# Scores of two heads from separate projections on 64 rows each, and v's low part taken on TensorE and ScalarE

### What is the reference?

```python
def _mha(x, Wq, Wk, Wv, Wr, lnw, lnb, H, no):        # H = 2, no = 64
    q, k, v = (heads(Wq), heads(Wk), heads(Wv))       # x W^T, split in heads
    att = softmax(einsum('bhfd,bhgd->bhfg', q, k) / sqrt(no))
    o = einsum('bhfg,bhgd->bhfd', att, v)
    o = relu(o + x Wr^T)
    return layernorm(o) * lnw + lnb
h = x                                                 # 512 x 40 x 64
for l in range(3): h = _mha(h, ...)                   # widths 64, 128, 128 in; 128 out
return sigmoid(h.reshape(512, -1) @ Wf.T + bf)
```

### What was edited?

In layers 1 and 2 the queries and the keys are projected (y_ps's first half holds the queries of both heads, the second half the keys), each with a weight scaled by the square root of 64. The queries' parts go straight to q_hi and q_lo. The scores are taken head by head, with 64 rows (the head's own) and 40 columns per matmul, each head into a PSUM bank of its own, instead of 128 rows and 80 columns for both. The transposed input moves into y_ps. From unit 6 on v's low part is made by TensorE (it subtracts v_hi in PSUM) and copied by ScalarE; before, VectorE did it for all units but the last two. Layer 0 is as it was.

```diff
+QK_SCALE = W_SCALE ** 0.5
-        s_ps, xt_ps = pb("s_ps"), pb("xt_ps")
-        w_ps = xt_ps
+        s_ps = pb("s_ps", H)
+        xt_ps = y_ps
+        w_ps = s_ps[:, 512:1024]
+        def pe_subtracts_v(k):
+            return k >= 6
 # ScalarE
-                for buf, q in ((x0, q_hi),) if layer(k) == 0 else ((x_hi, q_hi), (x_lo, q_lo)):
-                    ins = act.activation(q_columns(q, k), by_sample(x_columns(buf, k), tiles(k) * SPT), ACT.Copy)
+                act.activation(q_columns(q_hi, k), by_sample(x_columns(x0, k), tiles(k) * SPT), ACT.Copy).then_inc(q_done, 1)
 # copy_y_hi
+                if layer(k) > 0 and h == 0:
+                    act.wait_ge(scores_ready, k - PAD_BUFS + 1)
+                    act.activation(q_columns(q_hi, k), by_sample(y_ps[:, 0:cols], tiles(k) * SPT), ACT.Copy).then_inc(y_hi_copied, 1)
+                    return
             def slot(k):
                 copy_v_hi(k - 2)
-                spread(k + 1)
+                if pe_subtracts_v(k - 2):
+                    copy_pe_v_lo(k - 2)
 # VectorE, copy_y_lo
+                if layer(k) > 0 and first == 0:
+                    dve.tensor_tensor(q_columns(q_lo, k), by_sample(y_ps[:, 0:cols], tiles(k) * SPT), q_columns(q_hi, k),
+                                      ALU.subtract).then_inc(y_lo_copied, 1)
+                    return
             def slot(k):
-                copy_v_lo(k - 2)
+                if not pe_subtracts_v(k - 2):
+                    copy_v_lo(k - 2)
             def end():
-                copy_v_lo(14)
...
-                copy_v_lo(15)
 # TensorE
-            def scores_weights(l):
-                pe.wait_ge(qk_copied, l)
...
             def transpose_input(k):
                 pe.wait_ge(normed_done, k - STREAMS + 1)
-                if k == STREAMS:
-                    pe.wait_ge(a_lo_done, LAYERS)
+                pe.wait_ge(y_lo_copied, H * k if k == STREAMS else H * (k - 1) + 1)
 # scores, layers 1 and 2
-                            x_h, x_l = q_window(q_hi, k, n), q_window(q_lo, k, n)
-                            parts = ((x_h, hi), (x_h, lo), (x_l, hi))
-                        for m, (xs, y) in enumerate(parts):
-                            ins = pe.matmul(s_ps[:, t * H * F:(t + 1) * H * F], xs, y,
-                                            start=(s == 0 and m == 0), stop=(s == SPT - 1 and m == len(parts) - 1))
+                        for m, (q, y) in enumerate(((q_hi, y_hi), (q_hi, y_lo), (q_lo, y_hi))):
+                            for h in range(H):
+                                rows = slice(h * HD, (h + 1) * HD)
+                                at = h * 512 + t * F
+                                ins = pe.matmul(s_ps[:, at:at + F], q_window(q, k, n, rows), y[rows, 1, keys],
+                                                start=(s == 0 and m == 0), stop=(s == SPT - 1 and m == 2))
             def slot(k):
                 scores(k)
+                if pe_subtracts_v(k - 2):
+                    subtract_v_high(k - 2)
```

More of the change, by code:

```diff
@@ L73, in build @@
         affine = sb("affine", [D, LAYERS - 1, D])
-        w_qk = sb("w_qk", [D, 2, D])
         a_hi = sb("a_hi", [D, LAYERS, H, D], f16)
@@ L152, in build @@
         affine_built = sem("affine_built")
-        qk_copied = sem("qk_copied")
         layer_weights_ready = sem("layer_weights_ready")
@@ L186, in build @@
         v_low_ready = sem("v_low_ready")
-        end_v_lo_copied = sem("end_v_lo_copied")
+        pe_v_lo_copied = sem("pe_v_lo_copied")
         dots_padded = sem("dots_padded")
@@ L241, in dve_dots, with v_place, v_lows_to @@
             return tiles(k) if k == UNITS - 1 else 2
+        def pe_subtracts_v(k):
+            return k >= 6
+        def v_place(k):
+            return {UNITS - 2: UNITS, UNITS - 1: UNITS - 1}.get(k, k + 1)
+        def v_lows_to(k):
+            return v_place(k) - 6
         def x_lo_wait(engine, k):
@@ L261, in q_columns, with q_window, scores_view, maxima_view @@
             return buf[:, k % PAD_BUFS, PAD:PAD + n * P].rearrange("p (n w) -> p n w", w=P)[:, :, 0:F]
-        def q_window(buf, k, n):
+        def q_window(buf, k, n, rows=slice(0, D)):
             at = PAD + n * P - n % SPT * F
-            return buf[:, k % PAD_BUFS, at:at + WIDE]
+            return buf[rows, k % PAD_BUFS, at:at + WIDE]
+        def scores_view(k):
+            nt = tiles(k)
+            if layer(k) == 0:
+                return s_ps[0:P, 0:nt * H * F].rearrange("p (a f) -> p a f", f=F)
+            return s_ps[0:P, :].rearrange("p (h c) -> p h c", h=H)[:, :, 0:nt * F].rearrange("p h (t f) -> p h t f", f=F)
+        def maxima_view(k):
+            th = tiles(k) * H
+            return smax[:, 0:th] if layer(k) == 0 else smax[:, 0:th].rearrange("p (h t) -> p h t", h=H)
         def by_sample(ap, n):
@@ L503, in spread @@
                     act.wait_ge(q_hi_zeroed, 1)
-                if k == STREAMS:
-                    act.wait_ge(q_lo_zeroed, PAD_BUFS)
                 if exists(k - PAD_BUFS):
@@ L508, in spread @@
                 x_lo_wait(act, k)
-                for buf, q in ((x0, q_hi),) if layer(k) == 0 else ((x_hi, q_hi), (x_lo, q_lo)):
-                    ins = act.activation(q_columns(q, k), by_sample(x_columns(buf, k), tiles(k) * SPT), ACT.Copy)
-                ins.then_inc(q_done, 1)
+                act.activation(q_columns(q_hi, k), by_sample(x_columns(x0, k), tiles(k) * SPT), ACT.Copy).then_inc(q_done, 1)
             def a_high(l):
-                act.wait_ge(a_ready, H * (l + 1))
-                act.activation(a_hi[:, l, :, :], a_view(l), ACT.Copy, scale=W_SCALE).then_inc(a_hi_done, 1)
+                if l == 0:
+                    act.wait_ge(a_ready, H)
+                else:
+                    act.wait_ge(layer_weights_ready, l)
+                act.activation(a_hi[:, l, :, :], a_view(l), ACT.Copy, scale=W_SCALE if l == 0 else QK_SCALE).then_inc(a_hi_done, 1)
             def vr_weights_high(l):
@@ L523, in vr_weights_high @@
                 act.activation(vr_hi[:, l, :], source, ACT.Copy, scale=W_SCALE).then_inc(vr_hi_done, 1)
-            def copy_qk(l):
-                act.wait_ge(layer_weights_ready, l)
-                act.activation(w_qk[:].rearrange("p n d -> p (n d)"), w_ps[:, 0:2 * D], ACT.Copy).then_inc(qk_copied, 1)
             def copy_y_hi(k, h):
@@ L553, in copy_v_hi, with copy_pe_v_lo @@
                     .then_inc(v_hi_copied, 1)
-            def copy_end_v_lo(k):
-                act.wait_ge(v_low_ready, UNITS - k)
+            def copy_pe_v_lo(k):
+                act.wait_ge(v_low_ready, v_lows_to(k))
                 act.activation(v_lo[:, k % V_BUFS, 0:tiles(k), :], vr_view(0, k), ACT.Copy, scale=1.0 / P_SCALE)\
-                    .then_inc(end_v_lo_copied, 1)
+                    .then_inc(pe_v_lo_copied, 1)
             def copy_pt_hi(k, half):
@@ L618, in begin @@
                 copy_x_hi(3)
-                copy_qk(1)
+                a_high(1)
                 vr_weights_high(1)
@@ L629, in begin @@
                 copy_pt_hi(0, 1)
-                a_high(1)
                 spread(3)
@@ L641, in begin @@
                 copy_pt_hi(1, 1)
-                copy_qk(2)
+                a_high(2)
                 vr_weights_high(2)
@@ L657, in begin @@
                 copy_y_hi(5, 0)
-                a_high(2)
                 add_eps(1)
@@ L669, in begin @@
                 copy_v_hi(3)
-                spread(6)
                 copy_y_hi(6, 0)
@@ L698, in end @@
                 copy_v_hi(14)
+                copy_pe_v_lo(14)
                 sum_weighed(12)
-                spread(17)
                 copy_y_hi(17, 0)
@@ L709, in end @@
                 copy_v_hi(15)
+                copy_pe_v_lo(15)
                 sum_weighed(13)
@@ L718, in end @@
                 copy_v_hi(16)
-                copy_end_v_lo(17)
-                copy_end_v_lo(16)
+                copy_pe_v_lo(17)
+                copy_pe_v_lo(16)
                 copy_pt_hi(17, 0)
@@ L775, in a_low @@
                 dve.wait_ge(a_hi_done, l + 1)
-                dve.scalar_tensor_tensor(a_lo[:, l, :, :], a_view(l), W_SCALE, a_hi[:, l, :, :], ALU.mult, ALU.subtract)\
+                dve.scalar_tensor_tensor(a_lo[:, l, :, :], a_view(l), W_SCALE if l == 0 else QK_SCALE, a_hi[:, l, :, :],
+                                         ALU.mult, ALU.subtract)\
                     .then_inc(a_lo_done, 1)
@@ L793, in maxima @@
             def maxima(k):
-                th = tiles(k) * H
-                scores = s_ps[0:P, 0:th * F].rearrange("p (a f) -> p a f", f=F)
                 dve.wait_ge(scores_ready, k + 1)
-                dve.tensor_reduce(smax[:, 0:th], scores, AX.X, ALU.max).then_inc(max_done, 1)
+                dve.tensor_reduce(maxima_view(k), scores_view(k), AX.X, ALU.max).then_inc(max_done, 1)
             def shift(k):
-                th = tiles(k) * H
-                scores = s_ps[0:P, 0:th * F].rearrange("p (a f) -> p a f", f=F)
```

(61 more changed lines are left out.)

### What does the profiler show before the change?

The page is one execution under the profiler, slowest core; times in us unless marked ns, Lnnn a source line. Parts: engine busy times, 40 slices in busy tenths (PEclk is TensorE's granted clock), DMA queues, the critical chain, the costliest instruction groups (busy, mean ns, idle before and its releaser), DMA issues. The chain is left out here.

```text
span 110.5 us, 4021 instructions; the slowest of 8 cores (109.6 to 110.5 us)
## 1 busy us (share of the span) xinstructions
PE 99.9 (90%) x1416; PEld 81.2 (73%) x1416; DVE 103.8 (94%) x351; ACT 94.1 (85%) x257; POOL 86.4 (78%) x146
## 2 busy tenths in 40 slices
PE   5899799999899999999999999999999999996700
PEld 1337577887778797879798989797888897974600
DVE  5785989999999999999999999999999999999992
ACT  4655999999899899989898898998999887859950
POOL 6950399599999999999687999798999747569770
PEclk9999999999999999999999999999999999999996
DMA  3789100000000000000000000000000000000000
GB/s 84 90 183 328 34 0 6 3 9 0 3 0 6 0 0 6 0 6 0 0 9 3 0 6 0 0 6 0 0 6 0 9 0 3 9 0 0 0 0 0
DMA packets 1408, 2.23 MB, mean 20 GB/s; under 512 B 309, under 2 KB 1005, under 8 KB 1389
## 3 DMA queue, kind: packets, MB, share of 16 engines
q1 hardware_dynamic: 1309, 1.90, 7.2%
q10 hardware_dynamic: 80, 0.09, 0.2%
HBM read 1.99 MB, written 0.00 MB: 18 GB/s over the span
## 5 line engine op out<-in xcount | busy, mean ns | idle before, releaser
L384 POOL TENSOR_TENSOR probs<-expd,rsum_own 120x480 f32<-120x480 f32 (+1 forms) x36 | 32.5, 925 | 1.5 <-POOL rsum_own L372 0.2
L534 ACT ACTIVATE y_hi<-y_ps 128x480 f16<-128x480 f32 (+1 forms) x36 | 18.9, 538 | 4.9 <-PE s_ps L1198 2.3
L395 POOL TENSOR_TENSOR rstd<-var_eps,minus_half 120x4 f32<-120x4 f32 (+1 forms) x18 | 17.2, 958 | 6.4 <-ACT var_eps L594 6.2
L1198 PE MATMUL s_ps<-y_hi,q_hi 128*128 128x80 f16 x198 | 21.4, 205 | 0.8 <-DVE y_lo L789 0.8
L1198 PE MATMUL s_ps<-y_lo,q_hi 128*128 128x80 f16 x198 | 21.4, 205 | 0.0
L401 POOL TENSOR_SCALAR normed<-o_sb,neg_mean,rstd 120x128 f32<-120x128 f32 x44 | 19.3, 453 | 2.1 <-POOL rstd L395 2.1
L832 DVE TENSOR_TENSOR pt_lo<-pt_ps,pt_hi 120x480 f16<-120x480 f32 (+3 forms) x25 | 19.8, 806 | 0.3 <-ACT pt_hi L565 0.2
L1198 PEld LDWEIGHTS s_ps<-y_hi,q_hi 128*128 128x128 f16 x198 | 18.7, 102 | 1.8 <-ACT y_hi L534 1.2
L1198 PEld LDWEIGHTS s_ps<-y_lo,q_hi 128*128 128x128 f16 x198 | 18.6, 102 | 0.4 <-issue 0.2
L789 DVE TENSOR_TENSOR y_lo<-y_ps,y_hi 128x480 f16<-128x480 f32 (+1 forms) x32 | 18.2, 603 | 0.3 <-ACT y_hi L534 0.2
L565 ACT ACTIVATE pt_hi<-pt_ps 120x480 f16<-120x480 f32 (+1 forms) x36 | 17.8, 554 | 0.2 <-PE pt_ps L1210 0.2
(11 more groups left out here) (137 smaller groups left out, 300.5 us busy)
## 6 DMA issues: line engine op xcount, KB each, us to landing
w_in<-in_w SPq DMA_DIRECT2D x2, 256.0 KB, 6.8
x_t<-in_x SPq DMA_DIRECT2D x1, 420.0 KB, 7.4
x_t<-in_x SPq DMA_DIRECT2D x2, 120.0 KB, 4.8
x_t<-in_x SPq DMA_DIRECT2D x1, 240.0 KB, 6.4
read_out_in<-in_read_out SPq DMA_DIRECT2D x1, 180.5 KB, 7.5
w_qk_in<-in_w_qk SPq DMA_DIRECT2D x1, 128.0 KB, 2.5
w_vr_in<-in_w_vr SPq DMA_DIRECT2D x1, 128.0 KB, 5.7
x_t<-in_x ACTq DMA_DIRECT2D x1, 90.0 KB, 2.7
```

Of the source, the lines that this page charges most:

```text
L384: pool.tensor_tensor(probs[:, half * TILES:half * TILES + nt, :, :], expd[:, k % 2, own, :].rearrange("p a (s f) -> p a s f", s=1).to_broa ...
L395: pool.tensor_tensor(rstd[:, k % NORM_BUFS, 0:nt], var_eps[:, k % 2, 0:nt], minus_half[:, 0:nt], ALU.pow).then_inc(rstd_done, 1)
L534: act.activation(y_hi[:, h, 0:cols], y_ps[:, h * 512:h * 512 + cols], ACT.Copy).then_inc(y_hi_copied, 1)
L1198: ins = pe.matmul(s_ps[:, t * H * F:(t + 1) * H * F], xs, y, start=(s == 0 and m == 0), stop=(s == SPT - 1 and m == len(parts) - 1))
```

### How long did it take before?

| | |
|---|---|
| median of 3 runs | 112.5 us (112.29 to 113.0) |
| profiled execution, its own time | 112.23 us |
| its span, slowest core | 110.5 us (cores 109.6 to 110.5) |
| granted TensorE clock, mean of a core | 0.982 to 0.990 |
| PE busy | 99.9 us, 90% |
| PEld busy | 81.2 us, 73% |
| DVE busy | 103.8 us, 94% |
| ACT busy | 94.1 us, 85% |
| POOL busy | 86.4 us, 78% |

### Faster or slower?

The kernel now needs 3.8% more time.

The changed kernel takes 116.9 us (median of 4 runs, 116.67 to 117.22) where the kernel before takes 112.48 us beside it: ratio 1.038, 95% interval 1.035 to 1.042. It is slower by 4.4 us. The profiled execution took 116.77 us, its slowest core spans 115.1 us, and the granted clock is as before (0.980 to 0.993).

What follows compares the result with a forecast made beforehand. The prediction took TensorE to bound the slots. Gains of 0.3 us in ten slots, about 0.7 in the start and 1.2 in the tail gave 112.5 - 2.2 = 110.3 us, range 106.5 to 118.

Steps and rivals of the forecast that it cites:

- TensorE bounds the slots: In the slots, TensorE's matmuls start without a gap; relief of VectorE and ScalarE pays only where TensorE gives way.
- a pair of heads, if it runs side by side: Scores on TensorE: two 40-column matmuls on different array rows take about 29 ns; held somewhat likelier than no overlap.
- The strongest way to the other side: Scores on TensorE: halves do not overlap, 72 x 29 = 2.09 us, 0.8 more per unit; about 120 us, or 116 halfway.
- the scores save 0.26 us per unit and the subtraction of v_hi costs 0.23: TensorE, per 4-tile unit: scores 1.30 to 1.04 us, v_hi's subtraction adds 512 columns; 0.3 us gained in ten slots.
- TensorE may stall 0.1 to 0.2 us in a slot: Transposed input shares y_ps and waits for q_lo, ScalarE's v_lo ahead of that chain; 0.1 to 0.2 us a slot.
- the start gains 0.7 us: In the start, building Wq-Wk products goes away, about 0.7 us gained, an estimate.
- the tail gains 1.2 us: In the tail, VectorE loses the v_lo of units 14 and 15, 1.2 us, most of it on the path.

### Why was the prediction wrong?

Forecast was 110.3 us, in a range of 106.5 to 118; measured were 116.9 us, slower by 3.8% (3.5 to 4.2). The main cause is that the transposed input lost its PSUM bank. The PSUM tensors take eight banks in both kernels; with two heads in a bank each the scores take two of them, and the transposed input went into the bank of the projected queries. With that sharing alone put into the old kernel the time rose from 112.99 to 117.15 us; TensorE's gaps ahead of the transposed input summed to 4.00 us over the ten slots from units 6 to 15, and to 3.94 us in the changed kernel. In the kernel before there were none there.

- That TensorE bounds the slots, with its matmuls starting without a gap: right, but for 0.37 us in ten slots. That is why every gap of TensorE costs time in full, and why taking 0.74 us of VectorE's work out of a 6 us stretch brought nothing.
- That a pair of heads, if it runs side by side, takes about 29 ns: right, and better, 25 ns for a pair. The strongest way to the other side, 72 matmuls one after the other and about 120 us, or 116 if the spacing falls halfway, did not come true. That 116.9 us lies near this 116 and inside the range is luck: the kernel is slower for another reason.
- That the scores save 0.26 us per unit and the subtraction of v_hi costs 0.23, 0.3 us gained in ten slots: the work came out better, 1.85 us less in ten slots (3.6 less for the scores, 1.75 more for v). Left out were the borders: about 0.1 us each time that TensorE goes from 128-row matmuls to the 64-row scores (0.20 us from the last value matmul to the first score where 0.11 had been) and 0.08 to 0.15 us back, 2.2 us in ten slots. The trace agrees with what the Trainium skill states, TensorEngine Tiling (Array Packing), Key Properties: "Mode switching requires drain", with about 0.1 us at each border. The borders show in every kernel here with the 64-row scores and in none with the old ones; no run took them away by themselves. Together: scores -3.6 + 2.2, v +1.75, about +0.35 us in place of -0.3.
- That TensorE may stall 0.1 to 0.2 us in a slot, as the transposed input shares y_ps with the queries: this is the step that failed. The mechanism was named, its size was too small and it was left out of the sum. It measured 0.26 to 0.68 us a slot, 3.94 us in ten. In the changed kernel's slot from 65.9 us on, v's low part and the queries' high part follow one another on ScalarE from 67.17 us, VectorE takes the queries' low part until 68.69, and the transposed input starts at 68.84, where TensorE was free for it at 68.59. The size could have been read from the kernel before. There TensorE starts the transposed input at 65.49 us, and VectorE takes both low parts out of y_ps in this stretch:

```profile
65.47 0.96 DVE L789 TENSOR_TENSOR y_lo<-y_ps,y_hi 128x360 f16<-128x360 f32 x2
```

By half of the 0.96 us, an estimate, the first of the two is done at about 65.95, 0.46 us after the transposed input has started; with the sharing alone the hole in that slot measured 0.44 us.

- That the start gains 0.7 us: it lost 0.94 us from the first scores to unit 6, and the sharing alone loses 1.05 there. That the tail gains 1.2 us, as VectorE loses the low parts of units 14 and 15: 0.48 came, and the sharing alone, which takes nothing from VectorE, shortens the tail by 0.50 us too. So no gain is shown to come from the moved low parts.

Moving v's low part to TensorE and ScalarE costs as well, though less: with it put back on VectorE, and the new scores kept, the kernel took 115.64 us, ratio 1.026 to the kernel before, where the change as made has 1.038. Moving it alone in the old kernel gave 119.1 us, since ScalarE, with its spreading copies still to do, was late in freeing the values' bank (3.96 us of gaps). So the parts do not add up: one engine's slack decides what the other part costs.

The Trainium skill, TensorEngine Tiling (Array Packing), Gotcha 1: PSUM Pressure, has the reason for the second score bank: row tiles of different rows must write to different banks. No run here put both heads into one bank.

Two attempts to undo the wait inside the changed kernel moved it. With the transposed input in the second score bank the kernel took 116.67 us and the scores waited for the transposed input's copies; with the transposed input taken after the probabilities it took 116.43 us and the queries' projection waited for VectorE's copy of it. Each time one bank holds two things in a slot, and each has to be written and then read out. In the second attempt the projection needs that copy as its operand as well, so this run by itself doesn't single out the bank. What the new scores would bring if the transposed input kept a bank of its own stays open: no run has that. The nearest evidence is four slots of the first of these two kernels in which no such wait fell: 22.13 us, against 21.83 before.

### What carries over to other kernels?

When a change takes a buffer away, add up the round of what then shares one (write, first reader, second reader, the queue in front of each) and compare it with when the next writer arrives; a gap on the engine that bounds the slot cost in full here, whatever the others saved. Test a part of the change alone on the old kernel: it told the cause when edits of the new kernel only shifted the wait. Here relief on engines that were not the bound, 3.6 us of VectorE's work and 5.8 of ScalarE's, bought no time.

### What did the runs show of the hardware?

Two matmuls of 64 rows and 40 columns on different halves of the array, each with its own weight load of 64 x 128, start at 25 ns per pair in a stream, 12.5 ns each, where one of 128 rows and 64 columns takes 29 ns. The Trainium skill, TensorEngine Tiling (Array Packing), Instruction Overhead, speaks of about 60 cycles per matmul on this chip, below which a shorter one gains nothing; at 2.4 GHz, the level granted in these slots (1.00 from 65 to 71 us), that is 25 ns, an estimate, and here it holds for the pair, not for the single matmul. Going from 128-row matmuls to the 64-row scores costs about 0.1 us, and going back 0.08 to 0.15.
